# Graph layer with edge softmax: eight scalar comparisons for the one-hots, reciprocals in PSUM, masks two steps ahead

## The diff under test

The one-hots of the columns are made by eight `tensor_scalar` of 196 elements a partition, bf16 in and out, each with a float32 value per partition, in place of one `tensor_tensor` of 1,568 elements with two broadcast operands. The last exponential of the reciprocal writes to the PSUM bank of the spread masks instead of `log_d` in SBUF; VectorE's quotient reads it there. To share the bank, the spread of the masks and its copy run two steps ahead and after the step's rows, and the reciprocal follows the copy.

```diff
-        col_ids = sb("col_ids", [P, NC, 2], BF16)
+        col_ids = sb("col_ids", [P, NC], BF16)
-        dst_c = sb("dst_c", [P, TILES, 2], BF16)
+        dst_c = sb("dst_c", [P, TILES, 2])
-        hot_c = sb("hot_c", [P, 2, G, NC, 2], BF16)
+        hot_c = sb("hot_c", [P, 2, 2 * G, NC], BF16)
+        inv_ps = same_ps
...
# VectorE
-                    v.tensor_tensor(quot[:, now(q.slot)], state[:, 2, now(q.slot)], log_d[:, q.slot % 2, :],
+                    v.tensor_tensor(quot[:, now(q.slot)], state[:, 2, now(q.slot)], inv_ps,
                                     ALU.mult).then_inc(divided, 1)
...
-                    v.tensor_tensor(hot_c[:, h.slot % 2],
-                                    col_ids[:, :, :].rearrange("p (a c) h -> p a c h", a=1).broadcast_to((P, G, NC, 2)),
-                                    dst_c[:, bass.ds(h.j * G, G), :].rearrange("p (k a) h -> p k a h", a=1).broadcast_to(
-                                        (P, G, NC, 2)), ALU.is_equal).then_inc(hot_c_made, 1)
+                    for k in range(G):
+                        for half in range(2):
+                            ins = v.tensor_scalar(hot_c[:, h.slot % 2, 2 * k + half, :], col_ids[:, :],
+                                                  dst_c[:, bass.ds(h.j * G + k, 1), half], None, ALU.is_equal)
+                    ins.then_inc(hot_c_made, 1)
...
# TensorE: from the head of the step (step + 1) to behind the transposes of hold (step + 2)
-                s = slot.step(1)
-                if s:
-
-                    wait(pe, same_copied, s.j)
-                    t.matmul(same_ps, pick[:, 0, :], masks[:, bass.ds(s.j * GROUP, GROUP)],
-                             start=True, stop=True).then_inc(same_spread, 1)
...
+                b = slot.step(2)
+                if b:
+                    wait(pe, divided, b.j - 3)
+                    wait(pe, same_copied, b.j)
+                    pe.sem_inc(same_open, 1)
+                    t.matmul(same_ps, pick[:, 0, :], masks[:, bass.ds(b.j * GROUP, GROUP)],
+                             start=True, stop=True).then_inc(same_spread, 1)
...
-                        ins = t.matmul(count_ps, hot_p[:, h.slot % 2, n, :], hot_c[:, h.slot % 2, n // 2, :, n % 2],
+                        ins = t.matmul(count_ps, hot_p[:, h.slot % 2, n, :], hot_c[:, h.slot % 2, n, :],
...
# ScalarE
-                s = slot.step(1)
-                if s:
-                    act.wait_ge(same_spread, s.j + 1)
-                    wait(act, held, s.j - RE + 1)
-                    a.activation(same_bc[:, s.slot, :], same_ps, ACT.Copy).then_inc(same_copied, 1)
...
-                    act.wait_ge(log_made, r.j + 1)
-                    a.activation(log_d[:, r.slot % 2, :], log_d[:, r.slot % 2, :], ACT.Exp, scale=-1.0).then_inc(inv_made, 1)
...
+                b = slot.step(2)
+                if b:
+                    act.wait_ge(same_spread, b.j + 1)
+                    wait(act, held, b.j - RE + 1)
+                    a.activation(same_bc[:, b.slot, :], same_ps, ACT.Copy).then_inc(same_copied, 1)
+                if r:
+                    act.wait_ge(log_made, r.j + 1)
+                    act.wait_ge(same_copied, b.j + 1 if b else NI)
+                    wait(act, divided, r.j)
+                    a.activation(inv_ps, log_d[:, r.slot % 2, :], ACT.Exp, scale=-1.0).then_inc(inv_made, 1)
```

More of the change, by code:

```diff
@@ L248, in gnn_resnorm @@
         turned = sem("turned")
+        same_open = sem("same_open")
         same_spread = sem("same_spread")
@@ L544, in _ @@
             then(v.tensor_copy(node_ids[:, :], node_ramp[:, :]), last=False)
-            then(v.tensor_copy(col_ids[:, :, :], col_ramp[:, :].rearrange("p (c n) -> p c n", n=1).broadcast_to((P, NC, 2))))
+            then(v.tensor_copy(col_ids[:, :], col_ramp[:, :]))
             for a in range(3):
```

## The computation

```python
msg = relu(x[src] + edge_attr) + EPS
m = segment_max(msg, dst)
e = exp(msg - m[dst])
denom = segment_sum(e, dst)
agg = segment_sum(e / denom[dst] * msg, dst)
h = relu(layer_norm((agg + x) @ W1.T + b1))
out = layernorm(x + h @ W2.T + b2)
```

## The kernel as it stood

| | |
|---|---|
| Time, median of 3 runs | 933.88 us (930.64 to 935.62) |
| The profiled execution | 930.95 us, span 929.2 us |
| Busy: PE / DVE / ACT / POOL | 740.7 / 724.0 / 709.2 / 588.8 us |
| Edge steps: L703 starts first and last | 41.5 and 530.0 us (49 times) |
| `hot_c`, L778 | 0.949 us, 49 times |
| `quot`, L746 | 0.669 us, 49 times |
| Second reciprocal part on ACT (Exp), L1033 | 0.63 us, 49 times |
| Chain that ended last: L494 (gathers) / issue | 33% / 19% of the span |

### Profiler output for the unedited kernel

How to read it: one execution, slowest core, us unless ns; L and a number is a source line. 1 busy time by engine, 2 the same in 40 slices (tenths; PEclk the granted TensorE clock), 3 DMA queues, 4 the chain that set the end, 5 groups by cost and what they waited for, 6 DMA issues and landing times.

```text
span 929.2 us, 15402 instructions
## 1 busy us (share of the span) xinstructions
PE 740.7 (80%) x3602; PEld 515.6 (55%) x3602; DVE 724.0 (78%) x1254; ACT 709.2 (76%) x1570; POOL 588.8 (63%) x602
## 2 busy tenths in 40 slices
PE   1488878777787778877788733999999999999996
PEld 1355655445555556555555512666666666666664
DVE  5699878877788777887778761888888888888887
ACT  0588767776677766777667432999999999999997
POOL 7777777777777777777777305655555555555540
PEclk9999887888887888887788756999999999999998
DMA  6335344434344334543343232333433334444431
GB/s 107 49 83 127 93 92 104 116 92 94 93 116 104 92 92 94 118 102 92 92 96 94 62 90 59 111 114 110 111 110 111 110 110 112 108 114 107 114 92 50
DMA packets 157188, 91.43 MB, mean 98 GB/s; under 512 B 71338, under 2 KB 147748, under 8 KB 157156
## 3 DMA queue, kind: packets, MB, share of 16 engines
q1 hardware_dynamic: 131890, 64.54, 25.2%
q0 software_dynamic: 18880, 25.73, 14.0%
q10 hardware_dynamic: 6392, 0.90, 0.7%
HBM read 52.31 MB, written 38.79 MB: 98 GB/s over the span
## 4 chain that ended last, share of the span: by engine, by line
POOL 33%; ACT 23%; issue 19%; DVE 7%; PE 5%; DMA 2%; ACTq 0%; DVEq 0%; POOLq 0%; SPq 0%
POOL x_src L494 33%; ACT below L1091 7%; ACT e_msg L1073 6%; DVE row_out L846 3%; ACT z_sq L1078 3%; ACT o_t L1096 2%; PE psum L962 2%; ACT z_log L1101 2%; ACT e_exp L1084 1%; PE psum L917 1%; PE psum L919 1%; DMA seg_rows<-mrg,cut_at 1%; DVE state L735 1%; DMA x_src<-in_x_dram,src_idx 1%; PE psum L970 1%
## 5 line engine op out<-in xcount | busy, mean ns | idle before, releaser
L494 POOL DMA_INDIRECT x_src<-in_x_dram,src_idx x368 | 372.6, 1013 | 112.1 <-issue 110.6
L517 POOL DMA_INDIRECT log_d<-seg_rows,pair_row x196 | 186.5, 952 | 154.6 <-DVE o_sum L822 107.6
L1048 ACT ACTIVATE row_out<-psum,eps_col 128x1024 f32<-128x1024 f32 x49 | 54.6, 1114 | 139.0 <-PE psum L925 138.9
L917 PE MATMUL psum<-ident,attr 128*128 128x128 f32 x392 | 114.2, 388 | 40.0 <-DMA x_src<-in_x_dram,src_idx 39.7
L1057 ACT ACTIVATE off_p<-node_ids,minus_p 128x128 bf16<-128x128 bf16 x392 | 119.2, 389 | 26.1 <-DVE mid_int L612 26.0
L703 DVE TENSOR_TENSOR_SCAN state<-same_bc,state,psum 128x512 f32<-128x512 f32 x49 | 62.8, 1281 | 92.6 <-PE psum L919 92.4
L962 PE MATMUL psum<-below,mean_w 128*128 128x512 f32 x196 | 110.7, 647 | 10.9 <-ACT below L1091 4.7
L917 PEld LDWEIGHTS psum<-ident,attr 128*128 128x128 f32 x392 | 91.0, 286 | 49.6 <-issue 29.0
L813 DVE SCALAR_TENSOR_TENSOR e_msg<-psum,b_c,e_exp 128x512 f32<-128x512 f32 x98 | 73.6, 751 | 51.4 <-ACT e_exp L1086 51.0
L954 PE MATMUL psum<-w_t,e_msg 128*128 128x64 f32 x784 | 108.3, 281 | 1.7 <-ACT e_msg L1073 1.7
L919 PE MATMUL psum<-ident,x_src 128*128 128x128 f32 x392 | 108.6, 374 | 0.0
(11 more groups left out here) (173 smaller groups left out, 1465.0 us busy)
## 6 DMA issues: line engine op xcount, KB each, us to landing
seg_rows<-row_out SPq DMA_DIRECT2D x98, 256.0 KB, 2.7
x_src<-in_x_dram SPq DMA_DIRECT2D x97, 128.0 KB
out_dram<-row_out SPq DMA_DIRECT2D x97, 128.0 KB, 1.8
attr<-in_edge_attr_dram SPq DMA_DIRECT2D x91, 128.0 KB, 2.4
x_src<-in_x_dram,src_idx POOLq DMA_INDIRECT x368
log_d<-seg_rows,pair_row POOLq DMA_INDIRECT x196, 2.6
attr<-in_edge_attr_dram ACTq DMA_DIRECT2D x6, 128.0 KB, 6.2
x_src<-in_x_dram,src_slot POOLq DMA_INDIRECT x24
```

What stands on the lines that cost most here:

```text
L494: nc.gpsimd.indirect_dma_start(out=x_src[:, slot, k, half, :], out_offset=None, in_=x, in_offset=bass.IndirectOffsetOnAxis(ap=which, axis= ...
L517: nc.gpsimd.indirect_dma_start(out=agg[:, j % 4, 2 * q:2 * q + 2, :].rearrange("p k c -> p (k c)"), out_offset=None, in_=seg_rows[0:NO_ROW ...
L917: t.matmul(msg_ps[:, s.slot % 2, k * P:(k + 1) * P], attr[:, s.slot, k].rearrange("p h c -> p (h c)"), ident[:, :], start=True, stop=False)
```

## Forecast, written ahead of the run

The prediction took GpSimd's gathers to set the pace in the edge steps. It summed 933.9 - 11 (quotient) - 5 (one-hots) + 0.6 (reciprocal) = 918.5 us, stated as 920 us after some absorption, between 907 and 936.

## On the chip

The kernel now needs 2.7% less time.

| | before | after |
|---|---|---|
| Time, median | 934.41 us (930.64 to 935.62) | 906.87 us (906.51 to 908.08) |
| Ratio | | 0.9734, 95% interval 0.9707 to 0.9761 |
| The profiled execution | 930.95 us, span 929.2 us | 906.51 us, span 904.7 us |
| Busy, PE / DVE / ACT / POOL | 740.7 / 724.0 / 709.2 / 588.8 us | 727.8 / 753.2 / 709.1 / 564.9 us |

The medians are of four executions each; the 933.88 us that the prediction starts from is the median of the first three before. The kernel is 2.7% faster, although VectorE works 29.2 us more. The groups of the whole execution after, as in the earlier trace rows: count, busy us, mean ns, idle before, releaser.

What follows compares the result with a forecast made beforehand.

Steps and rivals of the forecast that it cites:

- GpSimd's gathers set the pace.: Edge steps: eight gathers a step, each its own time plus 0.30 us of issue; VectorE waits 1.9 us a step.
- Two operations that read two SBUF tensors keep GpSimd out until they end.: VectorE's hot_c and quot in the edge steps lengthen gathers; 368 gathers lose about 27 us, 0.58 us a step.
- The quotient's share, 11 us: Quot with its second operand in PSUM no longer holds gathers up; some 40% of the loss, 11 us, comes back.
- I give back a quarter to a third of hot_c's 16 us.: One-hots as eight comparisons: the 1.4 us train always meets a gather, some slip in between; about 5 us gained.
- 16 us were counted as gained: Gains in the forecast's sum: 11 us from the quotient and 5 us from hot_c.
- The reciprocal adds 0.6 us in the last step.: On ScalarE the reciprocal follows the copy of the rows; time for it in every step but the last, 0.6 us.
- TensorE and VectorE may absorb a little: Allowance that these engines absorb a little of the gain: 918.5 us by the sum, stated as 920 us.
- The other side: a train that holds the shared access throughout, and up to 965 us.: Comparisons block gathers 1.2 us a step, costing 43 us less 11; 965 us worst, 942 half; slower by over 0.5%: 0.13.

## Afterwards

### Why the prediction was right on what holds the gathers up, and short in its size

**The main cause.** In the edge steps GpSimd issues one gather after the other and sets the pace. Before, gathers that began while VectorE ran an operation on two SBUF tensors were held up: 368 gathers took 372.6 us. With the quotient's second operand in PSUM and the one-hots in eight short comparisons they take 348.9 us, 23.7 us less; the last gather starts 24.5 us earlier, and the span is 24.5 us shorter. With the order alone changed the ratio to before was 1.0000 and the gathers took 372.7 us. With only the quotient put back to SBUF the ratio rose from 0.9734 to 0.9835, with only the one-hots put back to one operation to 0.9913.

**"GpSimd's gathers set the pace."** Right. They ran without a break before and after, 0.30 us apart, and the span fell with them although VectorE took 29.2 us more work.

**"Two operations that read two SBUF tensors keep GpSimd out until they end."** Right, with a condition that was not seen: the operation must already run when the gather begins. Then the gather takes longer by what is left of the operation, less 0.13 us. With the one-hots put back to one operation, one that started 0.18 us after its gather cost nothing. The Trainium skill, SBUF — State Buffer, section "SBUF: two separate sides", describes the pair of ports that VectorE shares with GpSimd as an exclusive lock, taken also by an operation with two SBUF inputs, then only against GpSimd's reads. By that rule a gather would lose time only where it reads; that fits the traces, since all excess beside two-input operations arises from those that run at a gather's start, but no run here shows directly when a gather reads. The section also says that the one that starts first has the pair for its whole instruction while the other blocks. This the traces do not bear out: the operation that started 0.18 us after its gather took 0.95 us, no longer than alone, although the gather beside it ran on for 0.76 us.

**The quotient's share, 11 us.** Right: alone it is worth 9.4 us by the ratios and 9.4 us in the gathers' busy time. That the estimate came so near is in part luck: it was made from two examples, and all overlaps in the trace of before add up to 5.4 us. The share moves with the place of the operation between the gathers; with only the quotient put back it was 10.2 us.

**"I give back a quarter to a third of hot_c's 16 us."** This is the step that failed. The prediction took it that a train of 1.4 us, longer than the distance of two gathers, always holds one of them up, for about 11 us in sum. The train took even more, 1.54 us in the median, and met gathers all the time, but held up practically none: of 87 gathers beside it, 4 ran over by more than 0.05 us, by 0.08 us at most. So practically the whole of this loss came back, not a third of it: the gathers beside the one-hots ran over by 18.8 us before and by 0.3 us after. Putting only the one-hots back to one operation cost 16.7 us by the ratios, and 10.9 us in the gathers of its profiled execution, the fastest of four. The whole excess was 368 x (1.013 - 0.944) = 25 us (27 us in the prediction, which took 0.94), and the change removed 24 us of it. 16 us were counted as gained.

**Why the train is harmless.** Two things are shown. With the one-hots made by eight two-input operations of the same 196 elements the gathers took 352.7 us, against 359.8 us with one operation and 348.9 us with eight one-input comparisons. So cutting the operation up removes most of the loss (7.1 of 10.9 us), and dropping the second input the rest (3.8 us). The traces also show how. With one input, a gather that begins inside the train waits for the comparison then running, not for the train. A comparison takes 0.26 us, and the gather loses what is left of it less 0.13 us, 0.08 us at most. The price is on VectorE's side: comparisons that began 0.5 to 0.8 us after a gather's start took 0.36 us in the median in place of 0.26, which fits into VectorE's idle time. With two inputs, a gather that began in the sixth or seventh comparison waited for the end of the train, 0.15 to 0.44 us; why only there stays open.

**"The reciprocal adds 0.6 us in the last step."** Right: it stands in the chain that ended last with 0.59 us, between two other operations of ScalarE. From the start of the write of the rows before it to the merge's matmul behind it pass 2.20 us, and 1.71 us before the change, so it adds 0.5 us. The row of the chain after:

```profile
521.14 0.59 ACT psum L1057
```

**"TensorE and VectorE may absorb a little", 1.5 us.** Wrong by that amount; nothing was absorbed.

**The other side: a train that holds the shared access throughout, and up to 965 us.** It did not come, for the reason above. It was no empty worry: late in a train of two-input comparisons gathers did wait for its end, and with one more tensor_scalar of 1,568 elements a step (one input, 0.57 us), the gathers ran 5.2 us longer and the kernel took 912.0 us in its one execution, 0.981 of the kernel before.

The forecast was 920 us, the result 906.87 us, 0.1 us under the lower end of the range, 907. The ratio of 0.9734, applied to the 933.88 us that the forecast started from, gives 909.0 us, just inside. Either way the gain was nearly twice the 14 us forecast.

### What to carry to other kernels

Where GpSimd's indirect DMAs set the pace, look at the longest of them, not the median, and lay them over VectorE's timeline: here each operation with two inputs in SBUF that ran at a gather's start, and a long one with a single input too, added what was left of it, less 0.13 us. Put one of two operands in PSUM, or cut the operation into short ones, even if VectorE then works longer, as long as it has idle time. Estimate the gain from the excess of the mean over the median, here 368 x 0.069 us = 25 us, before asking how much of it a new form gives back.

### What the runs showed of the hardware

- A gather of 0.944 us is held up by an operation with two SBUF inputs that is running at its start, by the rest of the operation less 0.13 us (1.11 us with 0.29 us left, 1.70 us with 0.88 us left). An operation with one SBUF and one PSUM input did not do so: of 55 gathers beside the quotient that reads PSUM none ran over by more than 0.01 us.
- A tensor_scalar of bf16 with one SBUF input did so at the gather's start, and once more from 0.83 us after it (1.07 us where it ended 0.96 us after the start). Where it began 0.53 us after the gather or later, it was itself held up: 0.81 us in place of 0.57 us. The Trainium skill, SBUF — State Buffer, section "Who interferes with whom", says that VectorE's 2-port modes contend with GpSimd altogether, and two-input operations only with its reads. That would fit a read at the gather's start and a write near its end; no run here separates the two accesses otherwise. The 1,568 elements in 0.57 us are 2.75 a nanosecond, against 1.65 for the two-input comparison of the same number (0.95 us).
- The one-input comparisons of 196 elements start 0.18 us apart in the median, and eight of them take 1.50 to 1.73 us; two other operations of 196 elements, from which the train had been estimated, start 0.17 us apart. The two-input comparisons of the same size start 0.17 us apart (1.43 us for eight).
